# Edge softmax of a graph network on one core: TensorE forms the logits in a PSUM bank and the running maximum scans that bank

## The chip, the core and the metric

The kernel runs on one core of a Trainium2 chip. The core has five engines with instruction streams of their own: TensorE (PE, matrix products and transposes; its results go to PSUM), VectorE (DVE, elementwise work and scans), ScalarE (ACT, functions such as exp and gelu), GpSimd (POOL, which here issues indirect gathers) and SyncE (SP, which issues plain DMAs). They are tied together by semaphores alone. SBUF and PSUM are the memories on the core, each of 128 partitions; a PSUM bank holds 512 fp32 numbers of a partition. The metric is the time of the whole program on the device in microseconds (us), as a median of runs; less is better. Line numbers, as L1900, are those of the kernel before.

## What is computed

The program computes four layers of a graph network on 3125 nodes and 103125 edges, which are sorted by their target. The change lies in the third layer, whose edge part is

```python
d = gelu(layer_norm(x @ Wd1 + bd1, g1, b1))
d = gelu(layer_norm(d @ Wd2 + bd2, g2, b2))         # a small network on each edge's three numbers
w1 = features @ W1; w2 = features @ W2; w3 = features @ W3
logits = w1[target] - w2[source] + d
e = exp(logits - seg_max[target])                   # seg_max: maximum of logits over a target's edges
a = e / denom[target]                               # denom: sum of e over a target's edges
out = segment_sum(a * (w3[source] + d), target)
```

with 64 features to an edge. `w1[target]` is the same for all edges of a target, so it falls out of the softmax, and the kernel works on `d - w2[source]`.

## The kernel before

`edge_softmax` handles all edges in 101 steps, numbered c = 2h + s (s = c mod 2 picks one of two buffers). The edges are cut into two halves; the 128 partitions are 2 halves x 64 features, and a step takes the next 512 edges of each half, one edge to a column. Since the edges are sorted, the softmax over a target's edges is made with scans along the columns: a running maximum `mx` that starts anew where a target starts (a mask `pen` there is -1e30, elsewhere 0), the factor `dec` by which a sum must shrink when the maximum grows, and two running sums: `s0` of e, and `s1` of e times (w3 + d). Every step takes the last column of the step before as the start of its scans.

What each engine does in a step c, in its own order:

- POOL (L1737): 8 indirect gathers of 128 rows each, which bring w2 and w3 of the edges' sources, interleaved, edges on partitions, into `got[:, s]`. It waits for the step's indices and for the transposes that last read this buffer, two steps back.
- PE, `turn_in`: when the step's gathers have landed, 4 transposes of w2 into the bank `w2p` (L1804) and 4 of w3 into `w3p` (L1808). Then `turn_out` of step c-1: 8 transposes of the running sums back to edges on partitions (L1818), and for later steps of the small network a linear product `linear_b` (L1831), `linear_a` (L1825) and `variance` (L1836), each fp32 over 512 columns. Variance waits for a square from ScalarE.
- DVE: `lg = dn - w2p` (L1891, `dn` is the small network's output), two small copies of the indices of step c+2 (L1871), `v3 = dn + w3p` (L1894), a copy of one column (L1898), the running maximum as a scan over `pen` and `lg` (L1900), `e = lg - mx` (L1905), `dec` in two instructions (L1906, L1908), `ev = e * v3` (L1912) after ScalarE has made exp(e), the scan of `s0` (L1915) after exp(dec), the normalisation `dn` of step c+1 (L1877), and the scan of `s1` (L1920).
- ACT: copies of the transposed sums out of PSUM (L1963), exp of e and of dec (L1954, L1956), logarithm and exponential for a reciprocal root (L1939, L1941), the square of step c+2 (L1935), the second gelu of step c+1 (L1945) and the first of step c+3 (L1930), with table loads between.
- SP: loads of the edge numbers (L1749) and of `pen` (L1754), stores of the running maximum (L1777) and of the sums' rows (L1764).

The order on each engine is written out by hand, and a loop runs two steps at a time. Step c's square stands behind its exponents on ScalarE, variance behind that on TensorE, and the next step's `turn_in` behind variance: so the steps form a chain as well through TensorE, VectorE and ScalarE. Line 2375 lies in a later layer (`sage_hidden`) and multiplies fp32 blocks of 128 x 128 with 128 columns; it isn't touched by the change.

Of the kernel before, what the change touches and what calls it, by code (L numbers as in the profile page):

```python
# [6 lines left out]
P = 128  # L7
N = 3125
E = 103125
F = 64  # L10
# [3 lines left out]
CT = 4  # L14
# [5 lines left out]
BANK = 512  # L20
# [3 lines left out]
ALU = mybir.AluOpType  # L24
# [1646 lines left out]
def edge_softmax(nc, d, k):  # L1671

    with ExitStack() as ctx:
        sb, ps, sem = tools(nc, ctx)
        idx = sb("es_idx", [P, 2, 2, CT], I32)
        opened = sem("es_opened")
        got = sb("es_got", [P, 2, CT, 4 * F])
        dn = sb("es_dn", [P, 2, BANK])
        pen = sb("es_pen", [P, 2, BANK], BF16)
        lg = sb("es_lg", [P, 2, BANK])  # L1680
        v3 = sb("es_v3", [P, 2, BANK])
        mx = sb("es_mx", [P, 2, BANK + 1])
        dec = sb("es_dec", [P, 2, BANK])
        e = sb("es_e", [P, 2, BANK])
# [8 lines left out]
            [sem(f"es_{x}{s}") for s in range(2)]  # L1693
            for x in ("idx_ready", "stored", "pen_loaded", "turned3_", "tops_stored"))
        gathered = [sem(f"es_gathered{s}", pool_dma=True) for s in range(2)]
        one = ("turned2", "lg_ready", "v3_ready", "max_ready", "pen_used", "dec_in", "e_in",
               "dec_ready", "e_ready", "ev_ready", "s0_ready", "s1_ready", "rows_turned", "rows_out", "carry", "zeroed",
               "passed")
        (turned2, lg_ready, v3_ready, max_ready, pen_used, dec_in, e_in,
         dec_ready, e_ready, ev_ready, s0_ready, s1_ready, rows_turned, rows_out, carry, zeroed, passed) = (  # L1700
             sem(f"es_{x}") for x in one)

# [13 lines left out]
        def steps(eng, step):  # L1716

            step(0, 0, LAST)
            with eng.Fori(0, NCH // 2 - 2) as h:
                step(h, 1, LAST)  # L1720
                step(h + 1, 0, LAST)
            for c in range(NCH - 4, NCH):
                step(c // 2, c % 2, LAST - c)

        with nc.Block() as block:
# [72 lines left out]
            def _(pe):  # L1798
                def turn_in(h, s):
                    c = 2 * h + s  # L1800
                    pe.wait_ge(gathered[s], 16 * 2 * CT * (h + 1))
                    pe.wait_ge(lg_ready, c)
                    for t in range(CT):
                        last = nc.tensor.transpose(w2p[:, t * P:(t + 1) * P], got[:, s, t, 0:4 * F:2], k["ident"][:, :])  # L1804
                    last.then_inc(turned2, 1)
                    pe.wait_ge(v3_ready, c)
                    for t in range(CT):
                        last = nc.tensor.transpose(w3p[:, t * P:(t + 1) * P], got[:, s, t, 1:4 * F:2], k["ident"][:, :])  # L1808
                    last.then_inc(turned3[s], 1)
# [23 lines left out]
                def variance(n):  # L1833
                    pe.wait_ge(sqd, n + 1)
                    pe.wait_ge(lned, n)
                    nc.tensor.matmul(pv[:, :], avg[:, :], sq[:, :], start=True, stop=True).then_inc(var, 1)  # L1836
# [16 lines left out]
                linear_b(1, 1, None)  # L1853
                linear_a(1, 0)
                variance(1)
                steps(pe, step)
                turn_out(NCH // 2, 0)

            @block.vector
            def _(dve):  # L1860
# [7 lines left out]
                def indices(h, s):  # L1868

                    for half in range(2):  # L1870
                        nc.vector.tensor_copy(  # L1871
                            idx[:, s, half, :],
                            k["src_idx"][:, bass.ds(half * HT + (2 * h + s) * CT, CT)]).then_inc(idx_ready[s], 1)
# [5 lines left out]

                indices(0, 0)  # L1880
                indices(0, 1)
                norm(0, 0)

                def step(h, s, left):
                    c = 2 * h + s
                    o = 1 - s
                    dve.wait_ge(geld2, c + 1)
                    dve.wait_ge(turned2, c + 1)

                    dve.wait_ge(gathered[s], 16 * 2 * CT * h + 16 * 2 * CT)  # L1890
                    nc.vector.tensor_tensor(lg[:, s, :], dn[:, s, :], w2p[:, :], ALU.subtract).then_inc(lg_ready, 1)  # L1891
                    indices(h + 1, s)
                    dve.wait_ge(turned3[s], h + 1)
                    nc.vector.tensor_tensor(v3[:, s, :], dn[:, s, :], w3p[:, :], ALU.add).then_inc(v3_ready, 1)  # L1894

                    dve.wait_ge(pen_loaded[s], 32 * h + 32)
                    dve.wait_ge(tops_stored[s], 16 * h)
                    nc.vector.tensor_copy(mx[:, s, 0:1], mx[:, o, BANK:BANK + 1]).then_inc(carry, 1)  # L1898
                    dve.wait_ge(lg_ready, c + 1)
                    nc.vector.tensor_tensor_scan(mx[:, s, 1:BANK + 1], pen[:, s, :], lg[:, s, :],  # L1900
                                                 mx[:, o, BANK:BANK + 1], ALU.add, ALU.max).then_inc(max_ready, 1)
                    dve.wait_ge(carry, c + 1)
                    dve.wait_ge(max_ready, c + 1)

                    nc.vector.tensor_tensor(e[:, s, :], lg[:, s, :], mx[:, s, 1:BANK + 1], ALU.subtract).then_inc(e_in, 1)  # L1905
                    nc.vector.tensor_tensor(dec[:, s, :], pen[:, s, :], mx[:, s, 0:BANK], ALU.add).then_inc(pen_used, 1)  # L1906
                    dve.wait_ge(pen_used, c + 1)
                    nc.vector.tensor_tensor(dec[:, s, :], dec[:, s, :], mx[:, s, 1:BANK + 1],  # L1908
                                            ALU.subtract).then_inc(dec_in, 1)
                    dve.wait_ge(e_ready, c + 1)  # L1910
                    dve.wait_ge(v3_ready, c + 1)
                    nc.vector.tensor_tensor(ev[:, s, :], e[:, s, :], v3[:, s, :], ALU.mult).then_inc(ev_ready, 1)  # L1912
# [597 lines left out]
```

## Time and profile before

| what | value |
| --- | --- |
| median of 3 runs | 3383.93 us (3379.92 to 3388.42) |
| the profiled execution: its own time | 3396.81 us |
| its span, first to last instruction | 3394.8 us |
| busy over the span: PE, DVE, ACT, POOL | 2168.0, 2350.9, 1857.5, 1070.9 us |
| the edge stage's gathers, first issue to last | 1766.1 to 2921.3 us |
| the steps' first and last L1891 | 1779.74 and 2925.70 us |

The profile is of one execution, so its rows are held against that execution's own time and not against the median. A row of the timeline has the start from the span's beginning, the duration, the engine, the line, the operation and the operands (out<-in); brackets tell how long the engine had been idle and what released it. "issue" means that nothing the profile shows was waited for. PEclk or the granted clock is TensorE's clock as a share of full speed: 1.00 is 2.4 GHz and 0.50 is 1.2 GHz. An average over the whole span says little here, since the four layers have different limits: what counts is the stretch from 1766 to 2926 us.

### The profile page before, as it was taken

How to read it: one execution, taken by the hardware profiler on the slowest of the kernel's cores; microseconds unless marked ns; L12 is line 12 of the kernel's file. 1: busy time of each engine (PE TensorE's matmuls, PEld its weight loads, DVE VectorE, ACT ScalarE, POOL GpSimd, SP SyncE). 2: the span in 40 equal slices, each digit the busy share in tenths (PEclk: the TensorE clock that was granted, in tenths of full speed). 3: DMA queues.
4: the chain of work that ended last, by engine and by line, in shares of the span. 5: the costliest groups of instructions: out<-in, count | busy, mean ns of one | idle time of the engine just before them, and what ended most of it. 6: DMA issues, size and time to landing. Idle time of an engine off the chain costs nothing. (4 is left out here: it accounts for less than half of the span.)

```text
span 3394.8 us, 40395 instructions
## 1 busy us (share of the span) xinstructions
PE 2168.0 (64%) x7467; PEld 1082.8 (32%) x7468; DVE 2350.9 (69%) x4531; ACT 1857.5 (55%) x2599; POOL 1070.9 (32%) x984
## 2 busy tenths in 40 slices
PE   3477777347776466737846666666666666329586
PEld 1122222133222222212233333333333333129576
DVE  3888888658999868669927677777777777561223
ACT  0133334327777444338827777777777777416254
POOL 1000000000101000004217777777777777500000
PEclk8666666555555589859957676776677676659788
DMA  2122222114555489615514444444444444338084
GB/s 76 40 77 87 82 82 84 61 39 155 193 205 213 162 339 374 252 59 212 212 34 128 121 129 128 124 134 123 125 130 123 134 123 131 83 149 335 10 344 150
DMA packets 233423, 489.02 MB, mean 144 GB/s; under 512 B 35166, under 2 KB 182446, under 8 KB 210918
## 3 DMA queue, kind: packets, MB, share of 16 engines
q1 hardware_dynamic: 206694, 433.86, 35.9%
q0 software_dynamic: 26688, 54.65, 6.5%
q8 instruction: 21, 0.34, 0.0%
q14 instruction: 20, 0.16, 0.0%
HBM read 322.72 MB, written 168.13 MB: 145 GB/s over the span
## 5 line engine op out<-in xcount | busy, mean ns | idle before, releaser
L1737 POOL DMA_INDIRECT es_got<-w,es_idx x808 | 899.1, 1113 | 335.6 <-issue 319.5
L1361 PE MATMUL acc<-src_hot,dst_hot 128*128 128x401 f16 x1008 | 353.0, 474 | 139.7 <-DVE src_hot L1338 98.6
L1836 PE MATMUL en_pv<-en_sq,avg 128*128 128x512 f32 x202 | 189.8, 1039 | 286.9 <-ACT en_sq L1935 283.8
L802 PE MATMUL pd_dn<-hT,pd_lhs 66*128 66x512 f32 (+1 forms) x350 | 282.8, 989 | 104.6 <-DVE pd_m L858 94.5
L1338 DVE TENSOR_SCALAR src_hot<-iota,col_key 128x400 f16<-128x400 f16 x1008 | 322.6, 320 | 0.0
L1336 DVE TENSOR_SCALAR dst_hot<-iota_blk,row_key 128x128 f16<-128x128 f16 x1008 | 254.3, 252 | 75.1 <-PE acc L1361 74.6
L1390 ACT COPY cbuf<-acc 128x401 f32<-128x401 f32 x200 | 98.7, 493 | 306.5 <-PE acc L1361 277.3
L1891 DVE TENSOR_TENSOR es_lg<-es_dn,es_w2p 128x512 f32<-128x512 f32 x101 | 69.5, 688 | 276.2 <-PE es_w2p L1804 276.2
L1963 ACT COPY es_rows<-es_rp 128x256 f32<-128x256 f32 x404 | 144.3, 373 | 151.5 <-PE es_rp L1818 133.3
L1361 PEld LDWEIGHTS acc<-src_hot,dst_hot 128*128 128x128 f16 x1008 | 102.4, 102 | 390.4 <-issue 386.2
L2198 ACT CAST n_ct<-n_tp 128x512 bf16<-128x512 f32 (+1 forms) x350 | 161.1, 572 | 117.7 <-PE n_tp L2216 117.7
L1034 PE MATMUL ns_acc<-ns_w,ns_val 128*65 128x512 f32 (+1 forms) x350 | 163.6, 620 | 68.7 <-DVE ns_w L994 68.7
L1818 PE MATMUL es_rp<-ident,es_s 128*128 128x128 f32 x808 | 192.9, 380 | 14.6 <-DVE es_s L1920 5.7
L802 PEld LDWEIGHTS pd_dn<-hT,pd_lhs 66*128 66x128 f32 x350 | 109.8, 330 | 277.6 <-DVE pd_m L858 155.0
L2216 PE MATMUL n_tp<-ident,n_cnt 128*128 128x128 f32 x1250 | 160.8, 287 | 28.7 <-DVE n_parts L2259 27.3
L788 POOL COPY pd_lhs<-hT 66x128 f32 (+1 forms) x25 | 37.4, 1520 | 441.2 <-PE pd_dn L802 331.6
L1804 PE MATMUL es_w2p<-ident,es_got 128*128 128x128 f32 x404 | 113.1, 434 | 90.8 <-DMA es_got<-w,es_idx 89.7
L1034 PE MATMUL ss_acc<-ss_w,ss_val 128*65 128x512 f32 (+1 forms) x350 | 145.9, 563 | 37.4 <-DVE ss_w L1559 24.8
L1419 POOL COPY deg_part<-cbuf 128x4 f32 x50 | 13.9, 278 | 482.7 <-ACT cbuf L1390 482.7
L2248 DVE COPY agg<-n_acc 128x64 f32 x50 | 11.2, 225 | 222.9 <-PE n_acc L2229 222.9
L1836 PEld LDWEIGHTS en_pv<-en_sq,avg 128*128 128x128 f32 x202 | 43.5, 268 | 371.5 <-issue 356.8
L2216 PEld LDWEIGHTS n_tp<-ident,n_cnt 128*128 128x128 f32 x1250 | 140.8, 144 | 43.9 <-DVE n_parts L2259 28.0
(492 smaller groups left out, 4914.6 us busy)
## 6 DMA issues: line engine op xcount, KB each, us to landing
n_cnt<-counts_part SPq DMA_DIRECT2D x50, 1600.0 KB, 8.8
rows<-es_rows SPq DMA_DIRECT2D x202, 256.0 KB, 2.7
counts_part<-cbuf SPq DMA_DIRECT2D x50, 800.0 KB, 3.6
pd_cnt<-counts_part SPq DMA_DIRECT2D x25, 1600.0 KB, 9.5
near<-pd_out SPq DMA_DIRECT2D x25, 1600.0 KB, 6.2
ns_near<-near SPq DMA_DIRECT2D x25, 1600.0 KB, 10.0
ns_cnt<-counts_part SPq DMA_DIRECT2D x25, 1600.0 KB, 6.8
ss_cnt<-counts_part SPq DMA_DIRECT2D x25, 1600.0 KB, 6.6
```

Of the source, the lines that this page charges most:

```text
L802: nc.tensor.matmul(dn[:, i, 0:w], lhs[:, s, :], k["hT"][0:W66, 0, a:a + w], start=True, stop=True).then_inc(prods, 1)
L1034: last = nc.tensor.matmul(acc[0:W65, i, 0:w], val[:, s, :], w_[:, s, a:a + w], start=False, stop=False, skip_group_check=True)
L1336: TS(dst_hot[:, s, i, :].unsqueeze(1), k["iota_blk"][:, :].unsqueeze(1), k["row_key"][:, bass.ds(BATCH * b + i, 1)], None, ALU.is_equal)
L1338: TS(src_hot[:, s, i, 0:PART].unsqueeze(1), k["iota16"][:, 0:PART].unsqueeze(1), k["col_key"][:, bass.ds(BATCH * b + i, 1)], None, ALU.is_ ...
L1361: last = nc.tensor.matmul(acc[:, bass.ds(banks[i], 1), 0:PART + 1], dst_hot[:, s, i, :], src_hot[:, s, i, 0:PART + 1], start=False, stop=F ...
L1737: pool.indirect_dma_start(got[:, s, t, half * 2 * F:(half + 1) * 2 * F], None, d["w23"], bass.IndirectOffsetOnAxis(ap=idx[:, s, half, t:t ...
L1804: last = nc.tensor.transpose(w2p[:, t * P:(t + 1) * P], got[:, s, t, 0:4 * F:2], k["ident"][:, :])
L1818: last = nc.tensor.transpose(rp[:, t % 2, i * P:(i + 1) * P], x[:, s, t * P:(t + 1) * P], k["ident"][:, :])
L1836: nc.tensor.matmul(pv[:, :], avg[:, :], sq[:, :], start=True, stop=True).then_inc(var, 1)
L1963: nc.scalar.copy(rows[:, s, t, :, :].rearrange("p h (q f) -> p h q f", f=F), rp[:, t % 2, 0:2 * P].rearrange("p (q h f) -> p h q f", q=2, ...
L2198: nc.scalar.copy((ct16 if small else ct)[:, s, a:a + w], tp[:, i % 3, 0:w]).then_inc(copied[s], 1)
L2216: last = nc.tensor.transpose(tp[:, i % 3, j * P:(j + 1) * P], cnt[:, s, a + j * P:a + (j + 1) * P], k["ident"][:, :])
```

## The change

TensorE now forms `dn - w2` in the bank `w2p` itself. At the head of `turn_in` an identity matrix times `dn` (512 columns) starts an accumulation in the bank; after the gathers have landed, four products add the gathered blocks times a negative identity (`minus`, made once on VectorE), in place of the four transposes. The buffer `lg` is gone. The scan of the running maximum and the subtraction that makes `e` read `w2p` from PSUM. TensorE waits for the network's output (`geld2`) and for `e` of the step before (`e_in`), as the bank is still being read by it; VectorE no longer waits for `geld2`. On VectorE the copies of the indices come first, ahead of the wait for the bank, and `v3` moves behind the second instruction of `dec`, just ahead of `ev`.

```diff
--- before.py
+++ after.py
@@ -1677,7 +1677,7 @@
         got = sb("es_got", [P, 2, CT, 4 * F])
         dn = sb("es_dn", [P, 2, BANK])
         pen = sb("es_pen", [P, 2, BANK], BF16)
-        lg = sb("es_lg", [P, 2, BANK])
+        minus = sb("es_minus", [P, P])
         v3 = sb("es_v3", [P, 2, BANK])
         mx = sb("es_mx", [P, 2, BANK + 1])
         dec = sb("es_dec", [P, 2, BANK])
@@ -1693,10 +1693,10 @@
             [sem(f"es_{x}{s}") for s in range(2)]
             for x in ("idx_ready", "stored", "pen_loaded", "turned3_", "tops_stored"))
         gathered = [sem(f"es_gathered{s}", pool_dma=True) for s in range(2)]
-        one = ("turned2", "lg_ready", "v3_ready", "max_ready", "pen_used", "dec_in", "e_in",
+        one = ("turned2", "minus_made", "v3_ready", "max_ready", "pen_used", "dec_in", "e_in",
                "dec_ready", "e_ready", "ev_ready", "s0_ready", "s1_ready", "rows_turned", "rows_out", "carry", "zeroed",
                "passed")
-        (turned2, lg_ready, v3_ready, max_ready, pen_used, dec_in, e_in,
+        (turned2, minus_made, v3_ready, max_ready, pen_used, dec_in, e_in,
          dec_ready, e_ready, ev_ready, s0_ready, s1_ready, rows_turned, rows_out, carry, zeroed, passed) = (
              sem(f"es_{x}") for x in one)
 
@@ -1798,10 +1798,13 @@
             def _(pe):
                 def turn_in(h, s):
                     c = 2 * h + s
+                    pe.wait_ge(geld2, c + 1)
+                    pe.wait_ge(e_in, c)
+                    nc.tensor.matmul(w2p[:, :], k["ident"][:, :], dn[:, s, :], start=True, stop=False)
                     pe.wait_ge(gathered[s], 16 * 2 * CT * (h + 1))
-                    pe.wait_ge(lg_ready, c)
                     for t in range(CT):
-                        last = nc.tensor.transpose(w2p[:, t * P:(t + 1) * P], got[:, s, t, 0:4 * F:2], k["ident"][:, :])
+                        last = nc.tensor.matmul(w2p[:, t * P:(t + 1) * P], got[:, s, t, 0:4 * F:2], minus[:, :],
+                                                start=False, stop=t == CT - 1)
                     last.then_inc(turned2, 1)
                     pe.wait_ge(v3_ready, c)
                     for t in range(CT):
@@ -1853,6 +1856,7 @@
                 linear_b(1, 1, None)
                 linear_a(1, 0)
                 variance(1)
+                pe.wait_ge(minus_made, 1)
                 steps(pe, step)
                 turn_out(NCH // 2, 0)
 
@@ -1879,34 +1883,30 @@
 
                 indices(0, 0)
                 indices(0, 1)
+                nc.vector.tensor_scalar(minus[:, :], k["ident"][:, :], -1.0, None, ALU.mult).then_inc(minus_made, 1)
                 norm(0, 0)
 
                 def step(h, s, left):
                     c = 2 * h + s
                     o = 1 - s
-                    dve.wait_ge(geld2, c + 1)
+                    dve.wait_ge(gathered[s], 16 * 2 * CT * h + 16 * 2 * CT)
+                    indices(h + 1, s)
                     dve.wait_ge(turned2, c + 1)
-
-                    dve.wait_ge(gathered[s], 16 * 2 * CT * h + 16 * 2 * CT)
-                    nc.vector.tensor_tensor(lg[:, s, :], dn[:, s, :], w2p[:, :], ALU.subtract).then_inc(lg_ready, 1)
-                    indices(h + 1, s)
-                    dve.wait_ge(turned3[s], h + 1)
-                    nc.vector.tensor_tensor(v3[:, s, :], dn[:, s, :], w3p[:, :], ALU.add).then_inc(v3_ready, 1)
-
                     dve.wait_ge(pen_loaded[s], 32 * h + 32)
                     dve.wait_ge(tops_stored[s], 16 * h)
                     nc.vector.tensor_copy(mx[:, s, 0:1], mx[:, o, BANK:BANK + 1]).then_inc(carry, 1)
-                    dve.wait_ge(lg_ready, c + 1)
-                    nc.vector.tensor_tensor_scan(mx[:, s, 1:BANK + 1], pen[:, s, :], lg[:, s, :],
+                    nc.vector.tensor_tensor_scan(mx[:, s, 1:BANK + 1], pen[:, s, :], w2p[:, :],
                                                  mx[:, o, BANK:BANK + 1], ALU.add, ALU.max).then_inc(max_ready, 1)
                     dve.wait_ge(carry, c + 1)
                     dve.wait_ge(max_ready, c + 1)
 
-                    nc.vector.tensor_tensor(e[:, s, :], lg[:, s, :], mx[:, s, 1:BANK + 1], ALU.subtract).then_inc(e_in, 1)
+                    nc.vector.tensor_tensor(e[:, s, :], w2p[:, :], mx[:, s, 1:BANK + 1], ALU.subtract).then_inc(e_in, 1)
                     nc.vector.tensor_tensor(dec[:, s, :], pen[:, s, :], mx[:, s, 0:BANK], ALU.add).then_inc(pen_used, 1)
                     dve.wait_ge(pen_used, c + 1)
                     nc.vector.tensor_tensor(dec[:, s, :], dec[:, s, :], mx[:, s, 1:BANK + 1],
                                             ALU.subtract).then_inc(dec_in, 1)
+                    dve.wait_ge(turned3[s], h + 1)
+                    nc.vector.tensor_tensor(v3[:, s, :], dn[:, s, :], w3p[:, :], ALU.add).then_inc(v3_ready, 1)
                     dve.wait_ge(e_ready, c + 1)
                     dve.wait_ge(v3_ready, c + 1)
                     nc.vector.tensor_tensor(ev[:, s, :], e[:, s, :], v3[:, s, :], ALU.mult).then_inc(ev_ready, 1)
```

## Rows read from the trace of the kernel before

**Rows 1.** Windows, the gathers' stretch: engines' busy us (count), clock, DMA share, GB/s

```profile
1766.10:2921.40 1155.30, 770.63 (x2198) 397.98 (x2198) 839.37 (x1301) 855.12 (x1302) 899.15 (x808) 0.71 0.45 126
```

**Rows 2.** Timeline of one step: start us, us, engine, instruction [idle <- releaser]

```profile
2301.27 1.52 POOL L1737 DMA_INDIRECT es_got<-w,es_idx  x1 [0.31 <-issue]
...
2304.43 1.13 PE L1804 MATMUL es_w2p<-ident,es_got 128*128 128x128 f32 x4 [1.62 <-DMA es_got<-w,es_idx]
...
2306.54 0.68 DVE L1894 TENSOR_TENSOR es_v<-es_dn,es_w3p 128x512 f32<-128x512 f32 x1
2306.84 0.94 POOL L1737 DMA_INDIRECT es_got<-w,es_idx  x1 [0.30 <-DVE es_idx L1871]
...
2307.20 1.28 DVE L1900 TENSOR_TENSOR_SCAN es_mx<-es_pen,es_mx,es_lg 128x512 f32<-128x512 bf16 x1
...
2309.19 0.69 DVE L1906 TENSOR_TENSOR es_dec<-es_pen,es_mx 128x512 f32<-128x512 bf16 x1
...
2309.53 1.17 POOL L1737 DMA_INDIRECT es_got<-w,es_idx  x1 [0.30 <-issue]
2309.91 0.69 DVE L1908 TENSOR_TENSOR es_dec<-es_dec,es_mx 128x512 f32<-128x512 f32 x1
...
2310.52 0.69 DVE L1912 TENSOR_TENSOR es_ev<-es_e,es_v 128x512 f32<-128x512 f32 x1
...
2311.00 1.02 POOL L1737 DMA_INDIRECT es_got<-w,es_idx  x1 [0.30 <-issue]
...
2311.39 1.29 DVE L1915 TENSOR_TENSOR_SCAN es_s<-es_dec,es_s,es_e 128x512 f32<-128x512 f32 x1 [0.18 <-ACT es_dec L1956]
...
2312.33 1.10 POOL L1737 DMA_INDIRECT es_got<-w,es_idx  x1 [0.30 <-issue]
...
2312.59 0.73 DVE L1877 SCALAR_TENSOR_TENSOR es_dn<-en_pb,pc,en_rs 128x512 f32<-128x512 f32 x1
...
2313.23 1.28 DVE L1920 TENSOR_TENSOR_SCAN es_s<-es_dec,es_s,es_ev 128x512 f32<-128x512 f32 x1
2313.73 1.53 POOL L1737 DMA_INDIRECT es_got<-w,es_idx  x1 [0.30 <-issue]
```

**Rows 3.** The gathers' line: count, min/median/max ns, first and last start us

```profile
L1737 POOL DMA_INDIRECT es_got<-w,es_idx x808: 940/1025/1952, 1766.1 to 2920.3; - x162
```

**Rows 4.** Waits in the stage: engine, line <- releaser: us in total, times, longest

```profile
PE es_w2p L1804 <- DMA es_got<-w,es_idx: 89.7, 65, 8.6
```

**Rows 5.** Timeline, an earlier step: the running maximum and one gather

```profile
1791.75 1.28 DVE L1900 TENSOR_TENSOR_SCAN es_mx<-es_pen,es_mx,es_lg 128x512 f32<-128x512 bf16 x1
1791.98 1.80 POOL L1737 DMA_INDIRECT es_got<-w,es_idx  x1 [0.30 <-issue]
```

**Rows 6.** Timeline, another step: gathers that start as VectorE's instruction starts

```profile
1815.06 1.29 DVE L1900 TENSOR_TENSOR_SCAN es_mx<-es_pen,es_mx,es_lg 128x512 f32<-128x512 bf16 x1
1815.10 0.94 POOL L1737 DMA_INDIRECT es_got<-w,es_idx  x1 [0.30 <-issue]
...
1816.34 0.94 POOL L1737 DMA_INDIRECT es_got<-w,es_idx  x1 [0.30 <-issue]
1816.45 0.69 DVE L1905 TENSOR_TENSOR es_e<-es_lg,es_mx 128x512 f32<-128x512 f32 x1
```

**Rows 7.** Timeline, the step after rows 2: TensorE's chain

```profile
2313.21 2.07 PE L1836 MATMUL en_pv<-en_sq,avg 128*128 128x512 f32 x2 [2.12 <-ACT en_sq L1935]
...
2314.39 0.81 ACT L1945 ACTIVATE es_dn<-es_dn,pc 128x512 f32<-128x512 f32 x1
...
2318.19 1.28 DVE L1900 TENSOR_TENSOR_SCAN es_mx<-es_pen,es_mx,es_lg 128x512 f32<-128x512 bf16 x1
...
2319.30 1.12 PE L1825 MATMUL en_pa<-en_attr,blk 8*128 8x512 f32 x2
```

**Rows 8.** Windows of line 2375's products alone, at the lower and the upper clock

```profile
3181.00:3187.00 6.00, 6.00 (x29) 6.00 (x30) 0.50 0.00 0
3187.40:3189.00 1.60, 1.60 (x16) 1.60 (x16) 1.00 0.00 0
```

## The prediction

> **What bounds the kernel now.** I read the stage by windows first, then the gathers' own line, the waits, and last the timeline of a step. The edge stage issues 808 gathers, 8 for each of 101 steps, in 1155.3 us [rows 1]: 11.44 us a step. GpSimd (POOL) is never out of work there: 899.15 us busy, and its rows in the timeline start 0.30 us after the one before, released by "issue" and by nobody's data [rows 2]. So the stage ends when POOL has issued its gathers, and a step gets shorter only if a gather does. The rows of the line run from 0.940 to 1.952 us [rows 3]. At 0.94 + 0.30, so 1.245 us from start to start, 808 gathers take 1006 us; the other 149 us, 1.48 us a step, are gathers that were held up.
>
> TensorE is released by the landing of gathers in 65 of 101 steps [rows 4]; in the other 36 its own chain (variance, turning, logits, scan, exponents, square, variance) came later. Two limits lie close together, then. VectorE's 839 us busy [rows 1] leave it idle for a quarter of the stage: it bounds nothing by its work, only by its place in the chain and by what it holds up on POOL.
>
> What holds a gather is seen in that step [rows 2]. The gather at 2313.73 takes 1.53 us and ends at 2315.26, 0.75 after the scan of line 1920 (2313.23 to 2314.51). Those at 2312.33, 2311.00 and 2309.53 end 0.76, 0.81 and 0.82 after the ends of lines 1915, 1912 and 1906. At 1791.98, behind the running maximum of line 1900, one takes 1.80 and ends 0.75 after it [rows 5]. An unhindered gather takes 0.94; so at about 0.94 - 0.75 = 0.19 us it needs something that such an instruction keeps until it ends. All of these read two tensors from SBUF. The gather at 2306.84 has its 0.19 in line 1894, which reads one tensor from PSUM, and takes 0.94; lines 1891 and 1877 read one too, and the gather let go at 2312.67 runs on beside 1877. At the very start of a holder a gather still passes: its 0.19 came 0.23 us into a scan and 0.08 into line 1905, and both took 0.94 [rows 6]. The Trainium skill (SBUF — State Buffer, Who interferes with whom) has the same rule: a VectorE instruction with two SBUF inputs contends with a GpSimd one that reads SBUF, one with a single SBUF input doesn't, and the later one blocks until the first has finished; the 1.80 agrees. The same section infers that tensor_tensor leaves descriptor generation alone, by which lines 1906 and 1912 would hold nothing; the 1.17 and 1.02 us beside them speak against that, and the measurement decides.
>
> **The change part by part.**
>
> *Removed from VectorE: the subtraction of line 1891.* Some 0.7 us a step like 1894, but with one SBUF tensor no holder. By itself it shortens only the way from a landed block to the scan.
>
> *The scan and the subtraction of line 1905 now read PSUM.* Each has one SBUF tensor left, so I take it that they hold no gather. That a PSUM source makes them no slower I take from line 1894, 0.68 us, beside line 1908's 0.69 from SBUF [rows 2]. No row shows a scan from PSUM: it lies between 0 (line 1894 holds nothing) and the whole hold of line 1900. The nearest row in kind of operands is 1894; I take 0, and the other end is a rival.
>
> *Line 1894 moves behind line 1908.* It still holds nothing, but line 1912 now waits for its result, and so comes 0.61 + 0.72 us behind 1908 (0.72 is the step from 1906 to 1908, also a wait for a result [rows 2]) in place of 0.61. Counting from the start of 1906 as 0, the new order is: 1906 to 0.69, 1908 from 0.72 to 1.41, 1894 from 1.33, 1912 from 2.05 to 2.74, 1915 from 2.66 to 3.94, line 1877 from 3.86, 1920 from 4.50 to 5.78. Before, 1920 started at 4.04. The exponent of dec is ready before 2.66 and adds no wait. Line 1877 comes 0.47 later; its successor on ScalarE starts at 2314.39 [rows 7], over 1 us after its end at 2313.31, which covers that. Without the cover it is 0.47 a step on TensorE's chain.
>
> *What the holds come to.* Gathers arrive every 1.245 us. Let the first moment of need that meets 1906 or 1908 fall at x between 0.10 and 1.345 (scans hold from about 0.24 after their start, the short ones I take from 0.10, a little past what is seen [rows 6]). For x up to 0.69 (47%) it waits for 0.75 (the end and 0.06, by the 0.81 above), on average 0.36; the next, at 1.995, passes just before 1912; the next, at 3.24, waits for 3.94 (0.70); the next, at 5.19, for 5.78 (0.59): 1.65 us. For x from 0.69 to 0.80 (9%): 0.71 + 0.59 = 1.30. Above 0.80 (44%): 0.40 behind 1908, 0.09 behind 1912, none in 1915, 0.49 behind 1920: 0.98. The mean is 1.32 us, against 1.48 now. So taking two of seven holders away saves only 0.16 us a step: what no longer waits behind the maximum waits behind the sums.
>
> *TensorE.* The four turnings of L1804 take 1.13 us at the lower clock, at 2304.43 [rows 2]. They become real fp32 products with 128 columns. Line 2375 does just such ones: 29 records in 6 us at granted 0.50, 16 in 1.6 at 1.00 [rows 8], two records to a product, so eight records are 1.66 or 0.80 us, with the last one's tail (0.2) about 1.87 or 1.0. The identity product over 512 columns is like L1836: 2.07 us at the lower clock; L1825 shows 1.12 at the upper [rows 7]; about 1.85 or 0.96 until the next may follow. It stands ahead of the wait for the gathers, behind variance and the second gelu (end 2315.20). While TensorE waits for a landing it is hidden; where its chain is later it isn't. From the start of variance to the scan the chain now takes 4.98 us (2313.21 to 2318.19). After: 2.1 (gelu, and its semaphore) + 1.85 + 1.87 + 0.27 (to VectorE, and the small copy) = 6.1 at 1.2 GHz, and 2.1 + 0.96 + 1.0 + 0.27 = 4.33 at 2.4 GHz. The chain's own step, from scan to scan (2307.20 to 2318.19), is 11.0 now: the gathers of that step were all issued by 2313.43 and not the last to come. It becomes 12.1 or 10.35. With the stage's granted clock of 0.71 [rows 1], 58% at the lower level, it is 10.35 + 0.58 x 1.75 = 11.36; at half and half 11.2. POOL's step is 8 x 1.245 + 1.32 = 11.28. So the two are level. I take the clock to be a little higher than now, since TensorE gets 1.3 to 2.6 us more of products a step and idles less (between variance at 2313.21 and the record before it, it had idled 2.12 [rows 7]); then POOL stays the later one, by little.
>
> *Waits.* The identity product waits for e_in and geld2. Behind it on TensorE stand the turnings, the rows' transposes and the two linear products; e_in is set by line 1905 several us earlier, so only geld2 counts, and it is in the 2.1. Indices are copied ahead of the turned block's wait, no later than now, and POOL needs them two groups on. SP's stores and loads hang on the scan and on 1906 as before, with no queue passed. The negative identity is made once: 0 to 0.3 us.
>
> *Sum.* 101 x (11.28 - 11.44) = -16 us. Against the profiled execution (3396.81 us, span 3394.8) that is 3381; this one lay 12.9 above the median, and against the median it is 3383.9 - 16 = 3368 us.
>
> **Rivals.**
>
> *TensorE's chain becomes the bound (slower).* For: 36 steps are its already, the identity product is exposed in just those, and variance at 2313.21 and the turning at 2304.43 both run at the lower level, so the dear places may be the slow ones. Against: at the stage's mean clock it only draws level. If three quarters of its time are at the lower level, a step is 10.35 + 0.75 x 1.75 = 11.66: 101 x 0.22 = +22, 3406 us; if all of it, 12.1 and 3451. It decides from 5.4 us between variance and scan (4.98 + 11.44 - 11.0).
>
> *The holds lock in (no change).* Counted from the end of a group, 1906 starts 1.64 (landing: 2302.79 to 2304.43 [rows 2]) + 1.0 + 0.27 + 1.99 (scan to 1906) = 4.90 later at the upper clock. The needs then fall at 0.57, 1.995, 3.24 and 5.19, the group ends at 6.53, and the step of 11.43 repeats itself: 3383 us. For it: the present rows repeat their holds just so. Against: it wants the upper clock in every step.
>
> *The cheap phase throughout (much faster).* With x above 0.80 the holds are 0.98 and POOL's step 10.94. The chain lets that through if two thirds of it are at the upper clock (10.35 + 0.35 x 1.75 = 10.96): some 11.0, -44, 3340 us.
>
> *The scan still holds gathers*, since its mask and its start value lie in SBUF. Then it does for POOL nothing that was meant, and the longer tail stays: 3384 to 3400 us.
>
> **How the numbers follow.** About 0.3%, 10 us, is what a measurement of this kernel can tell from no change. Forecast 3368: 0.37. Cheap phase: 0.07. Lock-in: 0.20. Scan still holding: 0.08, of it 0.05 within 10 us. TensorE's chain: 0.28, of it 0.05 so nearly level that it can't be told. That is 0.44 faster, 0.30 the same, 0.26 slower. The likeliest case by itself reaches from 3355 to 3373. The range goes from the cheap phase at 3340 into the chain's case, to 3420, and leaves out some 0.06 below and 0.12 above.
>
> **What would show it.** POOL's busy time over the gathers should fall from 899 to about 883 us; no gather should end 0.75 after the scan or after 1905; more should be held behind 1915 and 1920. From variance to scan should be under 5.4 us, and TensorE's wait for landings should stay in many steps. If POOL shows gaps well over 0.30 us, or TensorE's landing wait is gone, the chain has become the bound and the forecast is wrong; if gathers still end 0.75 after the scan, the rule of two SBUF inputs is.

## The result and the profile after

The change makes the kernel slower: 3436.39 us (3431.38 to 3439.82) against 3381.93 us (3378.82 to 3388.42) of the kernel before beside it, a ratio of 1.0157 with a 95% interval of 1.0136 to 1.0178. The forecast of 3368 us and its range up to 3420 us are both missed, on the side of the first rival.

| what | before | after |
| --- | --- | --- |
| the profiled execution: its own time | 3396.81 us | 3434.88 us |
| its span | 3394.8 us | 3432.9 us |
| gathers, first issue to last end, for one of 101 steps | 11.44 us | 11.87 us |
| of that held (over 0.94 us a gather) | 1.37 us | 1.32 us |
| of that idle beyond 0.305 us between gathers | 0.11 us | 0.59 us |
| scan of the maximum to the next one, mean | 11.46 us | 11.94 us |
| scan to the start of variance, mean | 6.01 us | 6.00 us |
| variance to the scan, mean | 5.44 us | 5.95 us |

The lower rows are worked out from all 808 gathers, 101 scans and the variances between them in the timeline. The answer to [rows 1], the windows of the gathers' stretch after the change (length, then busy us and count of PE, PEld, DVE, ACT and POOL, then the granted clock, DMA share and GB/s):

```profile
1756.90:2956.00 1199.10, 895.79 (x2794) 474.78 (x2794) 793.34 (x1193) 839.20 (x1293) 894.18 (x808) 0.78 0.44 121
```

The stretch is 44 us longer while POOL is 5 us less busy: POOL now idles. VectorE lost 46 us of work, TensorE gained 125, and the stage's granted clock rose from 0.71 to 0.78. The gathers' line, against [rows 3], has its median at an unhindered gather and no 1.952 any more:

```profile
L1737 POOL DMA_INDIRECT es_got<-w,es_idx x808: 938/944/1708, 1756.9 to 2955.0; - x162
```

The waits of the edge stage after the change (engine, tile and line, releaser: us in total, times, longest) name who is late now:

```profile
DVE es_mx L1897 <- PE es_w2p L1806: 316.4, 100, 3.7
...
POOL es_got L1737 <- issue: 284.8, 741, 2.2
PE en_pv L1839 <- ACT en_sq L1935: 226.0, 99, 3.7
...
PE es_w2p L1803 <- ACT es_dn L1945: 61.8, 79, 5.5
```

TensorE's wait for landings of [rows 4] is gone; VectorE waits for the four products (L1806) in every step. The page counts POOL's steps of 0.30 us as "issue" too, so that row alone doesn't show the new gaps; the table does. The timeline of a step (start, us, engine, instruction, [idle <- releaser]) shows the chain; L1839 is variance, L1803 the identity product, L1898 the scan:

```profile
2315.44 1.28 DVE L1915 TENSOR_TENSOR_SCAN es_s<-es_dec,es_s,es_e 128x512 f32<-128x512 f32 x1
2315.78 1.70 POOL L1737 DMA_INDIRECT es_got<-w,es_idx  x1 [0.30 <-issue]
...
2316.74 1.65 PE L1839 MATMUL en_pv<-en_sq,avg 128*128 128x512 f32 x2 [2.51 <-ACT en_sq L1935]
...
2317.92 0.81 ACT L1945 ACTIVATE es_dn<-es_dn,pc 128x512 f32<-128x512 f32 x1
...
2318.79 2.02 PE L1803 MATMUL es_w2p<-es_dn,ident 128*128 128x512 f32 x2 [0.40 <-ACT es_dn L1945]
...
2320.64 1.10 PE L1806 MATMUL es_w2p<-es_minus,es_got 128*128 128x128 f32 x8
...
2322.04 1.27 DVE L1898 TENSOR_TENSOR_SCAN es_mx<-es_pen,es_mx,es_w2p 128x512 f32<-128x512 bf16 x1
```

Variance waits for ScalarE's square, the identity product for the second gelu behind it, the four products for the identity product, the scan for them: 5.30 us here. The step before this one has its four products at 1.92 us. The windows of these stretches show the granted clock (column before the last two): idle, variance up to the identity product, identity product, four products, the work behind them.

```profile
2314.23:2316.74 2.51, 0.00 (x0) 0.01 (x1) 2.41 (x4) 2.46 (x5) 1.91 (x2) 1.00 0.99 303
2316.74:2318.79 2.05, 1.65 (x3) 0.29 (x3) 1.82 (x2) 2.04 (x3) 1.75 (x2) 0.61 0.59 134
2318.79:2320.64 1.85, 1.85 (x3) 0.83 (x3) 0.41 (x2) 1.83 (x2) 1.46 (x2) 0.51 0.16 38
2320.64:2321.57 0.93, 0.93 (x9) 0.93 (x8) 0.00 (x0) 0.06 (x1) 0.71 (x1) 1.00 0.24 66
2321.57:2325.50 3.93, 3.69 (x18) 1.79 (x16) 3.39 (x6) 1.96 (x6) 3.01 (x4) 1.00 0.24 64
```

TensorE idles 2.51 us at 1.00, starts variance, falls to 0.50 within it and stays there through the identity product; then it is at 1.00 through the four products and the work behind them, which isn't on the path from variance to the scan. The stage's mean of 0.78 is made of both. Over all 101 steps the identity product takes 2.01 us on average, 1.90 or more in nine steps of ten: nearly always the lower level.

### The profile page after: what moved, and what is told of

Its sections match the earlier page's. It is cut to its first block and busy times, and to the rows that moved or that the text cites. A ratio compares the mean times of both kernels' runs of the same rounds, so it can differ in the third digit from the quotient of the medians.

```text
span 3432.9 us, 41502 instructions
## 1 busy us (share of the span) xinstructions
PE 2291.6 (67%) x8073; PEld 1155.7 (34%) x8074; DVE 2310.3 (67%) x4431; ACT 1845.8 (54%) x2599; POOL 1067.3 (31%) x984
## 5 line engine op out<-in xcount | busy, mean ns | idle before, releaser
L1839 PE MATMUL en_pv<-en_sq,avg 128*128 128x512 f32 x202 | 152.5, 845 | 226.0 <-ACT en_sq L1935 226.0
L1963 ACT COPY es_rows<-es_rp 128x256 f32<-128x256 f32 x404 | 136.7, 373 | 292.5 <-PE es_rp L1821 286.5
L1803 PE MATMUL es_w2p<-es_dn,ident 128*128 128x512 f32 x202 | 202.7, 1107 | 64.0 <-ACT es_dn L1945 61.8
L1897 DVE COPY es_mx<-es_mx 128x1 f32<-128x1 f32 x101 | 15.5, 154 | 320.3 <-PE es_w2p L1806 320.3
L1806 PEld LDWEIGHTS es_w2p<-es_minus,es_got 128*128 128x128 f32 x808 | 182.0, 307 | 102.4 <-issue 102.4
L1806 PE MATMUL es_w2p<-es_minus,es_got 128*128 128x128 f32 x808 | 175.2, 390 | 0.0
L1821 PE MATMUL es_rp<-ident,es_s 128*128 128x128 f32 x808 | 151.3, 310 | 24.1 <-ACT es_rows L1963 17.5
```

The source lines that it names most:

```text
L1803: nc.tensor.matmul(w2p[:, :], k["ident"][:, :], dn[:, s, :], start=True, stop=False)
L1806: last = nc.tensor.matmul(w2p[:, t * P:(t + 1) * P], got[:, s, t, 0:4 * F:2], minus[:, :], start=False, stop=t == CT - 1)
L1821: last = nc.tensor.transpose(rp[:, t % 2, i * P:(i + 1) * P], x[:, s, t * P:(t + 1) * P], k["ident"][:, :])
```

## The experiments

Four kernels ran beside 3383.49 us (19 runs of the kernel before), then three beside 3387.14 us (13 runs). The columns "step", "held" and "idle" are those of the gathers in the table above; they are of one profiled execution each, which in e2 lies above its median (3360.78 us) and in e6 below (3365.31 us).

| kernel | median us | ratio to before (95%) | step | held | idle |
| --- | --- | --- | --- | --- | --- |
| before | 3381.93 | | 11.44 | 1.37 | 0.11 |
| after | 3436.39 | 1.0157 (1.0136 to 1.0178) | 11.87 | 1.32 | 0.59 |
| e1 no identity product | 3386.72 | 1.0017 (0.9995 to 1.0039) | 11.40 | 1.29 | 0.16 |
| e2 bank written by VectorE | 3349.23 | 0.9888 (0.9866 to 0.9910) | 11.07 | 1.00 | 0.12 |
| e3 idle products before variance | 3413.82 | 1.0084 (1.0060 to 1.0108) | 11.73 | 1.64 | 0.13 |
| e4 gathered products early | 3383.34 | 1.0000 (0.9983 to 1.0017) | 11.34 | 1.24 | 0.15 |
| e5 sums from the bank too | 3282.41 | 0.9686 (0.9667 to 0.9706) | 10.38 | 0.13 | 0.29 |
| e6 = e4, v3 first | 3372.31 | 0.9959 (0.9938 to 0.9980) | 11.26 | 1.14 | 0.16 |
| e7 = e2, v3 moved | 3361.89 | 0.9927 (0.9906 to 0.9948) | 11.17 | 1.09 | 0.12 |

### e1: without the identity product

Against the kernel after; the logits lack the network's output here.

```diff
                     pe.wait_ge(e_in, c)
-                    nc.tensor.matmul(w2p[:, :], k["ident"][:, :], dn[:, s, :], start=True, stop=False)
                     pe.wait_ge(gathered[s], 16 * 2 * CT * (h + 1))
...
-                                                start=False, stop=t == CT - 1)
+                                                start=True, stop=True)
```

> The changed kernel without its identity product: the bank holds minus the gathered block alone, so the network's output is left out of the logits; all waits stay. Theory A (TensorE's products between variance and scan, at the lower clock, made the step 11.94 us): from variance to scan falls from 5.95 us to between 3.4 (2.1 + 1.0 + 0.27) and 4.3 (2.1 + 1.9 + 0.27), the chain's step to 9.4 to 10.3, POOL's gathers bound the stage again at 11.2 to 11.4 a step, and the whole takes 3360 to 3385 us. Theory B (the moved instruction on VectorE and its later sums made the step longer): no more than 10 us are won, over 3420 us.

3386.72 us, 50 us below the kernel after and just above the span expected. From variance to the scan it is 5.41 us and not under 4.3, since TensorE now waits in it for landings. It does so in 95 steps (the wait's row, as above):

```profile
PE es_w2p L1805 <- DMA es_got<-w,es_idx: 158.1, 95, 7.0
```

The idle column falls from 0.59 to 0.16. The slowdown against the kernel before hangs on the identity product, then: with the scan from PSUM, the moved v3 and the new waits all still there, the time is level with before. It also shows how little the two holders that were taken away are worth in this order of instructions: 1.29 us a step is still held.

### e2: the change without TensorE's part

Against the kernel before: VectorE's subtraction stays and writes its result into the bank; scan and e read the bank. v3 stays where it was.

```diff
-                    pe.wait_ge(lg_ready, c)
+                    pe.wait_ge(e_in, c)
...
-                    nc.vector.tensor_tensor(lg[:, s, :], dn[:, s, :], w2p[:, :], ALU.subtract).then_inc(lg_ready, 1)
+                    nc.vector.tensor_tensor(w2p[:, :], dn[:, s, :], w2p[:, :], ALU.subtract).then_inc(lg_ready, 1)
...
-                    nc.vector.tensor_tensor_scan(mx[:, s, 1:BANK + 1], pen[:, s, :], lg[:, s, :],
+                    nc.vector.tensor_tensor_scan(mx[:, s, 1:BANK + 1], pen[:, s, :], w2p[:, :],
...
-                    nc.vector.tensor_tensor(e[:, s, :], lg[:, s, :], mx[:, s, 1:BANK + 1], ALU.subtract).then_inc(e_in, 1)
+                    nc.vector.tensor_tensor(e[:, s, :], w2p[:, :], mx[:, s, 1:BANK + 1], ALU.subtract).then_inc(e_in, 1)
```

> The kernel before with one part of the change: VectorE still subtracts, but writes the logits into the PSUM bank in place, and the scan and line 1905 read them there; TensorE's work and the order on VectorE stay. If an instruction with one SBUF tensor holds no gather, none ends 0.75 us after the scan or after 1905, POOL's busy time falls from 899 us by 0 to 20, and the time lies between 3362 and 3382 us (before: 3382). If sources in PSUM slow the scan or the subtraction, their rows show it (over 1.28 and 0.69 us), and the time is over 3385.

3349.23 us, faster than both kernels and below the span expected. The gathers' group on the page (busy us, mean ns | idle before) has 38 us less than before, where it is 899.1, 1113:

```profile
L1736 POOL DMA_INDIRECT es_got<-w,es_idx x808 | 861.5, 1066 | 337.0 <-issue 320.2
```

The idea of freeing POOL is sound; it was the way of filling the bank that cost more than it gave. The expectation was too small because it took the holds of the changed order. Here the scan of s0 holds gathers for 19 us in all against 60 in the kernel after (each gather's time over 0.94 us put down to the VectorE instruction that runs 0.19 us after its start). The place of v3 alone doesn't make that difference: e7, where v3 is moved, has 21 us there.

### e3: idle products that keep TensorE busy

Against the kernel after: eight products of 128 columns, whose result is overwritten, ahead of variance.

```diff
                 def variance(n):
-                    pe.wait_ge(sqd, n + 1)
                     pe.wait_ge(lned, n)
+                    for j in range(8):
+                        nc.tensor.matmul(pv[:, j % 4 * P:(j % 4 + 1) * P], avg[:, :], k["ident"][:, :],
+                                         start=True, stop=True)
+                    pe.wait_ge(sqd, n + 1)
```

> The changed kernel with eight idle products of 128 columns ahead of each variance, where TensorE idled 1.8 to 3.3 us: nothing that is used is computed by them. Theory A with the clock: the identity product and the four products then run at the upper clock, from variance to scan falls from 5.95 to 4.3 to 4.8 us, the step to 11.3 or POOL's, and the whole takes 3368 to 3390 us. If only the amount of work counts and not the clock, variance starts later by up to 1 us or nothing changes: 3430 to 3540 us.

3413.82 us: not as low as expected, but 22 us below the kernel after, by adding work alone. The windows of one step (idle; idle products, in two parts; variance; identity product; four products) beside those above:

```profile
2301.40:2302.62 1.22, 0.00 (x1) 0.00 (x1) 1.12 (x2) 1.19 (x3) 0.92 (x2) 1.00 1.00 277
2302.62:2304.50 1.88, 1.88 (x9) 1.88 (x10) 1.88 (x4) 1.86 (x3) 1.57 (x2) 0.52 0.93 264
2304.50:2306.14 1.64, 1.64 (x10) 1.64 (x9) 1.25 (x2) 1.63 (x3) 1.33 (x2) 0.51 0.49 124
2306.14:2307.00 0.86, 0.86 (x5) 0.38 (x3) 0.00 (x0) 0.84 (x2) 0.56 (x2) 1.00 0.00 0
2307.00:2308.07 1.07, 1.02 (x4) 0.20 (x2) 0.00 (x0) 0.90 (x1) 0.77 (x2) 1.00 0.21 61
2308.07:2309.11 1.04, 1.04 (x8) 1.04 (x9) 0.30 (x2) 0.00 (x0) 0.92 (x1) 1.00 0.23 63
```

The 3.5 us near the lower level that follow the idling here fall on products that nobody needs, and what stands on the path runs at 1.00. The groups by line between 1790 and 2900 us (busy us, mean ns of one record; two records make an identity product) say it for the stage, the kernel after first:

```profile
L1803 PE MATMUL es_w2p<-es_dn,ident 128*128 128x512 f32 x186 | 187.6, 1112 | 54.1 <-ACT es_dn L1945 52.9
L1806 PE MATMUL es_w2p<-es_minus,es_got 128*128 128x128 f32 x744 | 161.0, 389 | 0.0
```

and e3:

```profile
L1806 PE MATMUL es_w2p<-es_minus,es_got 128*128 128x128 f32 x760 | 114.1, 293 | 57.7 <-DMA es_got<-w,es_idx 56.1
...
L1803 PE MATMUL es_w2p<-es_dn,ident 128*128 128x512 f32 x190 | 104.4, 631 | 26.8 <-ACT es_dn L1948 26.8
```

So it was the products' lower clock that made the path too long: 1112 ns become 631, from variance to the scan is 4.62 us on average (4.3 to 4.8 expected), and TensorE waits for landings again (63 times, 60.2 us). Why only 22 us came back: POOL is the bound again (idle 0.13 us a step) and has fallen into a dear phase, 1.64 us held a step; nearly every step has a gather of about 1.70 us behind the scan of s0, as the one of 1.69 at 2302.97 in that step. That is the "holds lock in" rival, at a higher price; 0.27 us a step more held than before is 27 us of the 30 by which e3 is slower than the kernel before. e3 isn't a clean trial of the clock alone, since the idle products also delay variance itself by 1.08 us a step (scan to variance 7.08 against 6.00).

### e4: the gathered products ahead of variance

Against the kernel after: the four products open the accumulation ahead of variance, and the identity product alone stands behind the gelu.

```diff
+                    nc.tensor.matmul(w2p[:, :], k["ident"][:, :], dn[:, s, :], start=False, stop=True)\
+                      .then_inc(turned2, 1)
...
+                def less(h, s):
+                    pe.wait_ge(e_in, 2 * h + s)
+                    pe.wait_ge(gathered[s], 16 * 2 * CT * (h + 1))
+                    for t in range(CT):
+                        nc.tensor.matmul(w2p[:, t * P:(t + 1) * P], got[:, s, t, 0:4 * F:2], minus[:, :],
+                                         start=t == 0, stop=False)
...
+                    if left >= 1:
+                        less(h + s, 1 - s)
```

> The changed kernel with the four products of the gathered block ahead of variance (they open the accumulation, for the next step, when e has been read), and the identity product closing it. Theory A: only the identity product is left between variance and scan, 2.1 + 0.96 to 1.85 + 0.42 = 3.5 to 4.4 us, so the chain's step is 9.5 to 10.4 and POOL bounds the stage: 11.2 to 11.4 a step, 3360 to 3385 us, with TensorE waiting for landings ahead of the four products. Theory B: over 3420 us as in the changed kernel.

3383.34 us, as expected: the same products in another order, 53 us less. In one step of its timeline the products take the lower level where TensorE has to wait anyway, and variance to scan is 3.16 us (2304.01 to 2307.17):

```profile
2302.34 1.87 PE L1813 MATMUL es_w2p<-es_minus,es_got 128*128 128x128 f32 x8 [2.58 <-DMA es_got<-w,es_idx]
...
2304.01 1.91 PE L1841 MATMUL en_pv<-en_sq,avg 128*128 128x512 f32 x2
2305.71 1.16 PE L1802 MATMUL es_w2p<-es_dn,ident 128*128 128x512 f32 x2
...
2307.17 1.27 DVE L1903 TENSOR_TENSOR_SCAN es_mx<-es_pen,es_mx,es_w2p 128x512 f32<-128x512 bf16 x1
```

On average it is 3.75 us, with the identity product at 1.62 us, so the step shown is one of the shorter ones; TensorE waits for landings in 78 steps. POOL bounds the stage at 11.34 us, as it did before. The 0.1 us a step less than before doesn't show in the medians.

### e5: the sums' scans read the bank too

Against e2: v3 is made in place in `w3p`, dec in `w2p`, ScalarE's exponential of dec included. TensorE's turning of w2 therefore waits for the scan of s1 of the step before, which is the last to read that bank.

```diff
-                    nc.vector.tensor_tensor(v3[:, s, :], dn[:, s, :], w3p[:, :], ALU.add).then_inc(v3_ready, 1)
+                    nc.vector.tensor_tensor(w3p[:, :], dn[:, s, :], w3p[:, :], ALU.add).then_inc(v3_ready, 1)
...
-                    nc.vector.tensor_tensor(dec[:, s, :], pen[:, s, :], mx[:, s, 0:BANK], ALU.add).then_inc(pen_used, 1)
+                    dve.wait_ge(e_in, c + 1)
+                    nc.vector.tensor_tensor(w2p[:, :], pen[:, s, :], mx[:, s, 0:BANK], ALU.add).then_inc(pen_used, 1)
...
-                    nc.vector.tensor_tensor_scan(s0[:, s, :], dec[:, s, :], e[:, s, :], s0[:, o, BANK - 1:BANK],
+                    nc.vector.tensor_tensor_scan(s0[:, s, :], w2p[:, :], e[:, s, :], s0[:, o, BANK - 1:BANK],
...
-                    nc.scalar.activation(dec[:, s, :], dec[:, s, :], ACT.Exp).then_inc(dec_ready, 1)
+                    nc.scalar.activation(w2p[:, :], w2p[:, :], ACT.Exp).then_inc(dec_ready, 1)
```

> As e2_bank_by_vector, and VectorE writes v3 and dec into the banks in place too, so that lines 1912, 1908, 1915 and 1920 read one tensor from SBUF each. If it is two SBUF tensors that hold a gather, only line 1906 still does: holds of 0.1 to 0.3 us a step instead of 1.06, POOL's step 10.1 to 10.3. Then the chain through TensorE bounds the stage, at 10.7 to 11.0 a step (variance to scan 4.9 at the lower clock and 6.0 for the rest): 3320 to 3342 us. If the sums' scans hold gathers whatever they read, it stays at 3349 as e2_bank_by_vector.

3282.41 us, 105 us below the kernel before beside it: the version that beats both. Of the seven holders one is left, the first half of dec (L1904 here, mask and maximum both in SBUF), and 0.13 us a step is held. The gathers' group on its page:

```profile
L1734 POOL DMA_INDIRECT es_got<-w,es_idx x808 | 774.6, 959 | 354.2 <-issue 328.5
```

All gathers but 33 take 0.94 to 0.96 us, those that meet the sums' scans among them, as here in its timeline (a gather that starts 0.36 us into the scan of s1, and one 0.24 us into the scan of the maximum; between them the turning of w2, released by the scan of s1):

```profile
2309.75 1.27 DVE L1918 TENSOR_TENSOR_SCAN es_s<-es_w2p,es_s,es_ev 128x512 f32<-128x512 f32 x1
2310.11 0.95 POOL L1734 DMA_INDIRECT es_got<-w,es_idx  x1 [0.30 <-issue]
...
2311.08 1.13 PE L1801 MATMUL es_w2p<-ident,es_got 128*128 128x128 f32 x4 [0.19 <-DVE es_s L1918]
...
2313.85 1.27 DVE L1897 TENSOR_TENSOR_SCAN es_mx<-es_pen,es_mx,es_w2p 128x512 f32<-128x512 bf16 x1
2314.09 0.94 POOL L1734 DMA_INDIRECT es_got<-w,es_idx  x1 [0.53 <-issue]
```

The expectation was too timid in the chain: it had 4.9 us from variance to the scan, and the trace has 4.32 (6.11 for the rest). But it named the bound rightly. TensorE has no wait for a landing left in the stage, and POOL idles 0.29 us a step: its own need is 9.96 + 0.13 = 10.09 us, the chain's step 10.43. Freeing the last holder would bring nothing here; a shorter chain could bring up to 0.3 us a step.

### e6 and e7: the place of v3

e6 is e4 with v3 ahead of dec; e7 is e2 with v3 behind dec, as the change has it. The edit of e7, and the other way round in e6:

```diff
-                    dve.wait_ge(turned3[s], h + 1)
-                    nc.vector.tensor_tensor(v3[:, s, :], dn[:, s, :], w3p[:, :], ALU.add).then_inc(v3_ready, 1)
...
                                             ALU.subtract).then_inc(dec_in, 1)
+                    dve.wait_ge(turned3[s], h + 1)
+                    nc.vector.tensor_tensor(v3[:, s, :], dn[:, s, :], w3p[:, :], ALU.add).then_inc(v3_ready, 1)
```

> As e4_less_early, with v3 between line 1905's subtraction and dec, so that from dec to the sums VectorE's order and spacing are those of the kernel before. If the move of v3 shifted the sums against the gathers, 1915 holds 0.1 to 0.3 us a step again instead of 0.4 to 0.6, the holds fall from 1.28 to about 1.06 a step, POOL's step to 11.0 to 11.1: 3345 to 3365 us. If the place of v3 doesn't matter: 3375 to 3390 as e4_less_early.

> As e2_bank_by_vector, with the change's move of v3 alone added. If the move is what costs POOL (the sums' scans come later behind dec and hold a gather at their middle), holds rise from 1.06 to about 1.3 us a step and the time from 3349 to between 3362 and 3382 us, in spite of a shorter way to the scan. If the move is harmless: 3340 to 3352 us.

e6 is 3372.31 us, 11 below e4, and misses its span: the holds fall by 0.09 us a step only. e7 is 3361.89 us, 13 above e2, with 0.09 us a step more held. By the ratios to the kernel before that ran beside each, e6 lies 0.4% below e4 and e7 0.4% above e2, 13 to 14 us, so v3 behind dec is the dearer place in both orders of work; the intervals of the ratios are just apart for e4 and e6 and just touch for e2 and e7. So the move very likely costs something, but it is a small part. That it works by pushing gathers onto the scan of s0 holds for e4 against e6 (42.5 us and 28.7 us held there), not for e2 against e7 (19.0 and 20.6). In e7 the holds moved elsewhere: at the first half of dec they fell from 14.3 to 4.7 us, at its second half they rose from 2.1 to 22.9, and at ev from 5.6 to 10.5. What decides the phase there stays open.

## Why the prediction was wrong

*What bounds the kernel.* Right. POOL bounded the stage, held by VectorE instructions with two SBUF tensors, and TensorE's chain lay just below. In e5 the stretch shrinks with the holds: 1.24 us of them gone, the step 1.06 us shorter (POOL idles 0.18 us a step more, as the chain has become the bound).

*The rule of two SBUF tensors.* Right. After the change no gather whose 0.19 falls into the scan of the maximum (52 of them) or the subtraction of e (55) is held: none of these takes over 0.96 us. The scan took 1.27 us from PSUM against 1.28, the subtraction 0.69 as before. The rival in which the scan still holds is out. The Trainium skill (SBUF — State Buffer, Who interferes with whom) states that a VectorE instruction with at most one SBUF input, outside its two-port modes, uses its dedicated ports alone and doesn't contend with GpSimd; e5, where 1.37 us a step became 0.13, is the largest sign of it here.

*What the holds come to.* The total was right, 1.32 us a step predicted and 1.32 found, its parts less so. Of the 133 us that the trace after puts to a line, the two sums' scans have 60.5 and 56.3, the first half of dec 10.7; before it was 37.1 for the maximum, 16.0 and 58.4 for the sums and 17.6 for the first half of dec, 138 in all. What no longer waits behind the maximum waits behind the sums, as was said; the working put less on the scan of s0 (0.39 us a step, 0.60 found) and more on dec and ev (0.38, 0.16 found), so that the total met is partly luck. POOL's busy time fell by 5 us and not by 16, since part of the 1.48 from which the gain was counted was idle time and not holds (0.11 of it). Holds alone went from 1.37 to 1.32: even with POOL as the bound the forecast's 16 us would have been about 5.

*TensorE's chain.* Here is the step that failed: "I take the clock to be a little higher than now, since TensorE gets 1.3 to 2.6 us more of products a step and idles less [...]; then POOL stays the later one, by little." The first half of it came true: the granted clock of the stretch rose from 0.71 to 0.78. The second doesn't follow. The two bounds of the chain, 6.1 us from variance to scan at the lower level and 4.33 at the upper, were good: the steps range from 5.20 to 6.29 us, 6.12 in the middle, with the four products at the upper level in the shorter ones. Wrong was to go between them by the stage's mean clock. Ahead of variance TensorE idles 1.8 to 2.5 us; the clock falls in variance or just behind it, and the identity product meets the lower level in nearly every step, the four products in 79 of 100. The path from variance to the scan has a clock of its own: over 98 steps of the kernel before, windows cut there have a mean of 0.54, and the rest of the step has 0.83 while TensorE works and 0.89 while it idles. After the change the path has 0.62 and the rest 0.94 and 0.97. So the stage's mean was never that of the path, and it rose most off it. In the step of [rows 7], of the kernel before, the windows from variance to the scan and from there on are:

```profile
2313.21:2318.19 4.98, 4.57 (x17) 2.69 (x18) 2.71 (x8) 4.58 (x6) 3.76 (x5) 0.66 0.31 67
2318.19:2321.20 3.01, 2.23 (x7) 0.64 (x6) 2.87 (x6) 1.28 (x3) 2.40 (x3) 1.00 0.54 143
```

The forecast's own way gives 5.36 us from variance to scan at 58% lower level (4.33 + 0.58 x 1.77), and with the mean of 0.78 that the trace after shows, 44%, even 5.11. The measured 5.95 lies 92% of the way from the time at the upper level to that at the lower: (5.95 - 4.33) / 1.77. That is more than the 77% that a mean of 0.62 stands for, since part of the upper level falls into variance and saves nothing there: the identity product waits for the gelu and starts 2.1 us after the start of variance, whether that takes 1.1 us (30 steps) or 2.07 (21). With 5.95 in place of 4.98 the forecast's chain of 11.0 us becomes 11.97 us a step, and the trace has 11.94. Against the 11.46 of before that is 0.48 x 101 = 48 us in the stage. The two profiled executions lie only 38 us apart, since the one of before came to the stage 9 us later (1766.1 against 1756.9), in code that the change doesn't touch; the medians lie 54 apart. The row that would have told was at hand: the variance in [rows 7] takes 2.07 us after 2.12 of idling, and the rival named it.

*The rivals.* The first came true, in its mechanism and from its point of decision (5.4 us from variance to scan, 5.95 found). Its price with three quarters at the lower level, 11.66 us and 3406, was too low for the 92% found; its price for all of it, 3451, too high. Its chance of 0.28 rested on the same mean clock. Locked-in holds didn't come with the change but did with e3, dearer than thought. Holds as low as in the cheap phase came in e2 (1.00 us, 0.98 in the working), but in an order of instructions where v3 isn't moved, for which that working wasn't made: that the numbers meet is luck.

*What was costed at nothing.* The identity product "is hidden" while TensorE waits for a landing: this cover is what the change used up, for those waits are gone. The new waits and the moved copies of the indices were not tried alone. e1 carries them and is level with before, but so it carries what two holders less should have won: e7, with the transposes and the subtraction in place of the four products, without these waits and moved copies, and with v3 moved too, is 25 us below e1 (30 by the ratios), most of it in holds (1.09 us a step against 1.29). Which part of e1 costs that isn't shown. POOL at least waits no longer for the copies than before (15.2 us in all after, 16.1 before).

## What to carry to other kernels

Price work that is added to a chain at the clock that the engine has at that place, read from its neighbours on the path or from windows cut there, and not at the stage's mean: a mean that rises can rise elsewhere. Where indirect gathers bound a stage, an operand that moves from SBUF to PSUM can free them at no cost to VectorE, but here most of the gain came only when nearly all the holders had gone (e5), since a gather let go by one waits behind the next. When a product must be added to a chain, put it where the engine waits anyway (e4 against the change: the same products, 53 us).

## What was not expected of the hardware

- Added work made a kernel faster: sixteen more product records a step (e3) took 22 us off, by taking the lower clock upon themselves. The idle stretch itself shows 1.00 in both windows above; the fall comes after work sets in again.
- An instruction of VectorE that reads and writes the same PSUM bank costs next to nothing more: in e5 the subtractions that make the logits and dec in place take 0.70 us on average against 0.69 before, the sum that makes v3 0.73 (0.69 in the median) against 0.68. ScalarE's exponential in place took 0.58 us there, that of e from SBUF to SBUF 0.63.
- After the change most steps have one of two lengths, about 11.3 or 12.1 us. Of 100 steps, 79 have their four products at 1.78 to 1.92 us, 20 at 1.10 to 1.12; the 73 steps of 12 us and over are all among the 79.
